# Edges of a graph attention layer in two groups, by the image of their source

## Chip, cores, metric

One core of a Trainium2 chip runs the whole program in one launch. The metric is the device time of a run in microseconds, as the median of several runs. Engine names: PE is the matmul engine, DVE the vector engine, ACT the scalar engine, POOL is GpSimd, SP issues transfers.

## What is computed

The input is 4 images of 64 x 64 tokens with 128 channels, 16,384 tokens in all. Two layers follow one another: windowed attention and an MLP, then dilated attention and a mixture of experts whose router is a graph attention over the 16,384 nodes. What the change touches is that router:

```python
x_flat = x.reshape(M, Dc)
h = (x_flat @ W_gat).reshape(M, HEADS, NUM_EXPERTS)       # 4 heads x 4 experts: a row of 16
a_src = (h * att_src).sum(-1); a_dst = (h * att_dst).sum(-1)
e = leaky_relu(a_src[src] + a_dst[dst], 0.2)               # per edge and head, self loops included
ee = exp(e - segment_max(e, dst)[dst])
alpha = ee / (segment_sum(ee, dst)[dst] + 1e-16)
agg = segment_sum(h[src] * alpha[:, :, None], dst)         # then layer norm, mean over heads, top 2 of 4
```

The drawn list has 524,288 edges with indices up to 32,768. An edge whose destination is not among the 16,384 nodes counts nowhere; an index of a source past the end means the last node, and such edges are only counted for each node. What is left is some 131,000 edges.

## The kernel before

**Sort.** One key per edge, destination above source, is sorted bitonically on DVE, with PE and ACT for the turned passes (`sort_dve`, `sort_pe`, `sort_act`); SP stores the sorted keys to DRAM as SK (line 1350). `search_dve` (1490) and `search_pe` find with one-hot matmuls the block in which each node's run of edges ends. `block_count_dve` gives V, the number of blocks of 16,384 edges (128 partitions, 2 chunks of 64 columns); here V is 8.

**Images.** Each of 4 images goes through `l0conv`, `l0ffn`, `l1conv` and `gat` on DVE, ACT and PE, in program order. `gat` stores for each token a row of 20 values (h and a_src) in T, and a_dst in ADT. Beside image 0 POOL fetches key blocks (885, 890) and DVE counts in them (`last_counts_dve` in the windows of `l0conv`, `pos_dve` after image 0): this gives each node's first and last edge position. Beside image 1 POOL fetches the sorted keys back (895). SP fills R with zeros past V (1012) before it comes to the loads of image 1 (1019). Beside images 1 to 3 POOL scatters a_dst to the first edge of each node (988), paced by DVE's steps.

**Edges.** After image 3 `edges_prep_dve` takes keys apart in passes over 4096 columns. Then the edge stage runs over 16 chunks: POOL gathers the source rows of a chunk with 64 indirect transfers (996), DVE runs segmented scans over them, a running softmax along each partition (936 to 953), ACT takes the exponential between (965) and stores the chunk's running values to R (967). ACT's queue has expert tiles in between: 4 per block, 2 ahead of each chunk (`edges_act`, `experts_act`), each a load of 512 tokens (1203), matmuls on PE (1221, 1225), 12 activations and a store of Y (1212). ACT takes the tiles and the exponential strictly in this order. Buffers are double: the gather of a chunk waits for the scans two chunks before.

**Tail.** `carry_dve` joins the partitions' ends and patches one row of R per partition (1001, 1003). Then POOL gathers each node's last row of R with 128 indirect transfers (1006), 64 for each half of the nodes. `node_dve` computes the router of a half, `mix_dve` weights the experts' outputs, and ACT stores the result.

**Order.** There is no planner: each engine's queue runs its program in order, and semaphores join them. Loops over blocks run to the largest number of blocks, 32, with a test of V in each turn.

Of the kernel before, what the change touches and what calls it, by code (L numbers as in the profile page):

```python
# [205 lines left out]
def l0conv_dve(dve,n,PSB,b,m):  # L206
# [559 lines left out]
def gat_act(act,n,PSB,b,d):  # L766
# [20 lines left out]
NCK=NODES//512; EPI=4; MIX=4; NH=NODES//128//2; HALFTMP=70*NH; TMP0=3840  # L787

def declare_nodes(nc,ctx,n,SA,m):
# [34 lines left out]
    n.RE=n.VPAD[:,0:3072].rearrange("p (t k) -> p t k",k=24)  # L824
# [8 lines left out]
    x=[n.SBR[:,0:2560],n.SBR[:,2560:5120],SA[:,12800:15360],SA[:,15360:17920]]  # L833
# [14 lines left out]
def last_counts_dve(dve,n,m,j):

    part=slice(j*LASTS,(j+1)*LASTS)  # L850
    gb=m.SA[:,0:8192].rearrange("p (t k) -> p t k",k=BLK)[:,part]
    dve.wait_ge(n.last_ld[j%2],16*LASTS*(j//2+1))
    dve.tensor_tensor(gb,gb,m.THI1[:,part].bitcast(f32).unsqueeze(2).to_broadcast((P,LASTS,BLK)),ALU.is_lt); dve.drain()
    dve.tensor_reduce(n.LAST[:,part],gb,AX.X,ALU.add).then_inc(n.last_in,1)
# [22 lines left out]
def pos_pool(pool,m,n,d):  # L877
# [794 lines left out]
```

## Time and profile before

| | us |
|---|---|
| median of 3 runs | 5412.57 (5407.06 to 5430.62) |
| the profiled execution, as a run | 5429.4 |
| its span, first to last instruction | 5427.6 |
| DVE busy | 3297.5 (61%) |
| PE busy | 2847.2 (52%) |
| POOL busy | 1575.3 (29%) |
| ACT busy | 1498.1 (28%) |
| sort and search | 0 to 1006 |
| images 0, 1, 2, 3 | 1006 to 3678, some 650 to 700 each |
| edge stage | 3678 to 5059 |
| tail | 5059 to 5428 |

Busy shares are means over the whole span, and the stages differ: DVE carries the sort, DVE and PE together the images, POOL the edge stage. The profile is of one execution, and its own time is 17 us above the median of the runs.

### The profile page before, as it was taken

What the parts mean: (1) busy time and instruction counts of PE and PEld (TensorE: products, weight loads), DVE (VectorE), ACT (ScalarE), POOL (GpSimd) and SP (SyncE); (2) the same over time, 40 slices, a digit from 0 to 9 for tenths busy, and PEclk for the clock granted to TensorE, in tenths of its full rate; (3) what the DMA queues carried; (4) which work ended last, traced back from release to release, by engine and by line L of the source; (5) the groups of instructions that cost most, each with busy time, mean ns of one, the idle gap of its engine ahead of it and who ended that gap; (6) DMA issues with size and microseconds to landing.
All of it is one profiled execution on the core that took longest, in us unless ns stands there. A gap on an engine that the chain in (4) does not pass through costs nothing.

```text
span 5427.6 us, 81310 instructions
## 1 busy us (share of the span) xinstructions
PE 2847.2 (52%) x31169; PEld 1736.0 (32%) x31171; DVE 3297.5 (61%) x6494; ACT 1498.1 (28%) x3919; POOL 1575.3 (29%) x1576
## 2 busy tenths in 40 slices
PE   0001111598775987779877898672344344344033
PEld 0001111476324863258522684231112111112023
DVE  9999999787586875768667686762101101101178
ACT  0000000365202762047520574111122222222000
POOL 0000000153260001100001000116777777777550
PEclk9996555798876998679976898766677677667566
DMA  3000000620003000020000200004122222222255
GB/s 106 0 0 0 0 0 0 249 86 13 10 21 69 4 9 8 1 51 4 2 1 1 36 4 1 1 32 47 44 52 53 51 52 53 51 52 52 59 158 182
DMA packets 231354, 218.80 MB, mean 40 GB/s; under 512 B 98940, under 2 KB 188456, under 8 KB 221928
## 3 DMA queue, kind: packets, MB, share of 16 engines
q1 hardware_dynamic: 102408, 109.88, 6.4%
q10 hardware_dynamic: 78336, 81.27, 5.1%
q0 software_dynamic: 50272, 22.93, 3.4%
q8 instruction: 237, 3.88, 0.3%
q14 instruction: 101, 0.83, 0.0%
HBM read 92.04 MB, written 121.39 MB: 39 GB/s over the span
## 4 chain that ended last, share of the span: by engine, by line
PE 30%; DVE 25%; POOL 20%; DVEq 10%; issue 10%; ACT 3%; DMA 2%; ACTq 0%; SPq 0%; POOLq 0%
POOL SA_ L996 18%; DVE SA_ L1372 4%; PE PSB L385 3%; DVE SA_ L1362 3%; PE PSB L699 3%; PE PSB L681 3%; PE PSB L355 2%; PE PSB L539 2%; DVEq L1459 2%; PE PSB L527 2%; PE PSB L395 2%; DVE SA_ L603 2%; PE PSB L369 2%; PE PSB L366 1%; DVEq L1468 1%
## 5 line engine op out<-in xcount | busy, mean ns | idle before, releaser
L996 POOL DMA_INDIRECT SA_<-s_T,GIX x1024 | 989.5, 966 | 312.0 <-issue 312.0
L1221 PE MATMUL PSB<-VPAD,EH 128*128 128x512 f32 x512 | 302.9, 758 | 839.1 <-DMA VPAD<-s_TNT 839.1
L939 DVE TENSOR_TENSOR XPAD<-SA_ 128x256 f32<-128x256 f32 x16 | 7.0, 438 | 1111.7 <-DMA SA_<-s_T,GIX 1111.7
L988 POOL DMA_INDIRECT s_AEXP<-fill,SIX x128 | 149.0, 1164 | 1534.6 <-DVE SA_ L600 1450.7
L1482 PE MATMUL PSB<-ident,SA_ 128*128 128x128 f32 x448 | 81.9, 364 | 850.1 <-DVE SA_ L1449 588.8
L885 POOL DMA_INDIRECT SA_<-s_SK,BLKI x128 | 146.6, 1146 | 1164.5 <-DVE BLKI L1521 1004.8
L1221 PEld LDWEIGHTS PSB<-VPAD,EH 128*128 128x128 f32 x512 | 123.0, 248 | 1018.3 <-DMA VPAD<-s_TNT 864.9
L306 ACT ACTIVATE PRX<-PSB,MX 128x144 f32<-128x144 f32 x1024 | 375.3, 380 | 231.8 <-DVE MX L224 231.6
L1482 PEld LDWEIGHTS PSB<-ident,SA_ 128*128 128x128 f32 x448 | 76.3, 196 | 855.4 <-DVE SA_ L1449 592.5
L1394 ACT ACTIVATE SA_<-PSB 128x256 f32<-128x256 f32 x112 | 42.9, 383 | 887.3 <-PE PSB L1482 885.1
L385 PE MATMUL PSB<-ident,PRX 128*72 128x128 f32 x2048 | 278.5, 280 | 14.5 <-DVE PRX L230 14.3
L600 DVE TENSOR_TENSOR SA_<-PSB,VPAD 128x512 f32<-128x512 f32 x288 | 194.5, 685 | 112.4 <-PE PSB L699 112.3
L1372 DVE TENSOR_TENSOR SA_<-SA_ 128x2048 f32<-128x2048 f32 (+1 forms) x124 | 254.3, 2051 | 8.2
L1373 DVE TENSOR_TENSOR SA_<-SA_ 128x2048 f32<-128x2048 f32 (+1 forms) x124 | 253.4, 2043 | 0.0
L1206 ACT ACTIVATE SA_<-PSB,PRX 128x512 f32<-128x512 f32 x256 | 175.9, 687 | 270.5 <-PE PSB L1221 270.5
L259 DVE COPY VPAD<-PSB 72x512 f32<-72x512 f32 x256 | 175.6, 686 | 105.6 <-PE PSB L385 104.0
L385 PEld LDWEIGHTS PSB<-ident,PRX 128*72 128x72 f32 x2048 | 208.7, 117 | 68.0 <-DVE PRX L230 34.4
L1225 PE MATMUL PSB<-SA_,EW 128*128 128x512 f32 x512 | 224.9, 592 | 0.0
L224 DVE TENSOR_REDUCE MX<-PSB 128x4 f32<-128x576 f32 x256 | 192.9, 754 | 45.0 <-PE PSB L369 44.4
L306 ACT ACTIVATION_READ_ACCUMULATOR PRX<-PSB,MX 128x1 f32 x1024 | 209.2, 204 | 0.0
L230 DVE TENSOR_TENSOR PRX<-PRX,RSM 128x576 f32<-128x576 f32 x256 | 194.2, 759 | 19.7 <-issue 0.9
L699 PE MATMUL PSB<-PRX,EXPN 32*128 32x512 f32 (+1 forms) x576 | 201.4, 873 | 5.5 <-DVE SA_ L600 2.8
(407 smaller groups left out, 6874.0 us busy)
## 6 DMA issues: line engine op xcount, KB each, us to landing
s_R<-zero SPq DMA_DIRECT2D x144, 256.0 KB
s_Y<-VPAD ACTq DMA_DIRECT2D x32, 1024.0 KB, 4.3
SA_<-s_T,GIX POOLq DMA_INDIRECT x1024, 2.4
SB_<-s_Y SPq DMA_DIRECT2D x16, 1024.0 KB, 5.3
SA_<-s_Y SPq DMA_DIRECT2D x16, 1024.0 KB, 7.4
s_R<-XPAD ACTq DMA_DIRECT2D x16, 768.0 KB, 4.0
s_AEXP<-zero SPq DMA_DIRECT2D x32, 256.0 KB, 3.0
SA_<-in_x SPq DMA_DIRECT2D x16, 512.0 KB, 8.7
```

The source lines that it names most:

```text
L224: dve.tensor_reduce(n.MX[:,w%2,:],PSB[:,0:2048].rearrange("p (j x) -> p j x",j=4)[:,:,0:144],AX.X,ALU.max,negate=True).then_inc(n.s_mx,1)
L230: dve.tensor_tensor(n.PR_[:,w%2,:,:],n.PR_[:,w%2,:,:],n.RSM[:,w%2,:].unsqueeze(2).to_broadcast((P,4,144)),ALU.mult).then_inc(n.s_nrm,1)
L306: last=act.activation(n.PR_[:,w%2,j,:],PSB[:,j*512:j*512+144],ACT.Exp,bias=n.MX[:,w%2,j:j+1],accum_out=n.SM[:,w%2,j:j+1])
L385: last=pe.transpose(PSB[0:72,o:o+P],n.PR_[:,w%2,j,72*g:72*g+72],ident)
L600: dve.tensor_tensor(rows(to),rows(PSB[:,bank*512:(bank+1)*512]),tap(n.VD,m,TAPS[j]),ALU.mult).then_inc(n.s_p2,1)
L699: pe.matmul(PSB[:,bank*512:(bank+1)*512],n.EXPN[32*g:32*g+w,k%4,:],n.AT[32*g:32*g+w,:],start=True,stop=True).then_inc(n.s_ep,1)
L996: pool.indirect_dma_start(out=n.G[:,s,c,:],out_offset=None,in_=d["T"],in_offset=IOA(ap=n.GIX[s][:,c:c+1],axis=0)).then_inc(n.gath[s],16)
L1206: act.activation(n.HM2[:,m,:],PSB[:,(m%4)*512:(m%4+1)*512],ACT.Gelu,bias=n.B1M[:,m:m+1]).then_inc(n.moe_ge,1)
L1221: pe.matmul(PSB[:,(m%4)*512:(m%4+1)*512],n.WM1[:,m//2,(m%2)*P:(m%2+1)*P],n.TNC[:,s,:],start=True,stop=True).then_inc(n.moe_h,1)
L1225: for f in range(2): last=pe.matmul(PSB[:,(4+e)*512:(5+e)*512],n.WM2[:,2*e+f,:],n.HM2[:,2*e+f,:],start=(f==0),stop=(f==1))
L1372: dve.tensor_tensor(x,a,b,ALU.min)
L1373: return dve.tensor_tensor(y,a,b,ALU.max)
```

## The change

The sorted key gets the source's image half above the destination, so that edges with a source in images 0 and 1 (group 0, "near") stand ahead of those with a source in images 2 and 3 (group 1, "far"). Each group has its own number of blocks, VA and VB, its own tables T0 and T1, scattered a_dst (AEXP0, AEXP1) and running values R0 and R1.

SP copies keys and sources of each group from the sorted list into padded rows per partition, with 512 transfers from DRAM to DRAM (`relay_sync`), ahead of the loads of image 1. The zero fill now covers AEXP and R of both groups and is issued at the start. Once T0 is stored, POOL gathers the near rows with 512 transfers during images 2 and 3, and parks them in DRAM (GA); it does not wait for DVE's steps there. The scatters of a_dst are done for both groups: 256 instead of 128.

After image 3 the near chunks run first: their keys, a_dst and parked rows come by SP's loads. Then the far chunks run with POOL's gathers. A chunk's compare and its search for the first run's end are done in the chunk, and `edges_prep_dve` goes. The near group has 2 expert tiles per block, the far group 6. The carry runs once per group. POOL gathers a row of R0 and one of R1 for each node, 256 transfers, and `node_dve` joins the two partial softmaxes. The counting beside windows takes place in images 0 and 1, for three lists of positions (near ends, far ends, edges from the last node), with a third one-hot pass in the search and `last_dve` after image 1.

Its core (the two blocks at the end are cut to the lines that set the order):

```diff
 def edges_pool(pool,n,d,tick,V):
...
-    pool.wait_ge(n.np_rdy,1)
-    for t in range(NT):
...
-        pool.indirect_dma_start(out=d["AEXP"],...).then_inc(n.ad_sc,16)
...
-    with pool.Fori(0,NCH//2) as i:
-        with pool.If(i<V): gather(i)
...
-    for t in range(NT):
-        pool.indirect_dma_start(out=n.RE[:,t,:],out_offset=None,in_=d["R"],...).then_inc(n.re_g[t//NH],16)
+def near_pool(pool,n,d,tick,V):
...
+    pool.wait_ge(n.t_st,64); pool.wait_ge(n.relay,RELAYS); pool.wait_ge(n.np_rdy,2)
...
+        for s in range(2):
+            pool.wait_ge(n.nst[s],i*16+16); pool.sem_inc(tick,1)
...
+            for c in range(CH):
+                pool.indirect_dma_start(out=n.GA[:,s,c,:],out_offset=None,in_=d["T0"],in_offset=IOA(ap=n.GIX[s][:,c:c+1],axis=0)).then_inc(n.gath[s],16)
+        for s in range(2):
+            pool.wait_ge(n.gath[s],i*(CH*16)+CH*16); pool.sem_inc(tick,1)
+            pool.dma_start(GD[:,bass.ds(i*P+s*CH,CH),:],n.GA[:,s]).then_inc(n.ga_st[s],16)
+            pool.dma_start(n.GIX[s][:,:],I[:,bass.ds(i*P+(P+s*CH),CH)]).then_inc(n.nst[s],16)
...
+def edges_pool(pool,n,d,tick,VA,VB):
+
+    scatter_pool(pool,n,d,0,True)
+    near_pool(pool,n,d,tick,VA)
+    scatter_pool(pool,n,d,1,False)
+    scatter_pool(pool,n,d,2,False)
...
+    scatter_pool(pool,n,d,3,False)
...
+    def first_end(g):
+        for s in range(2): pool.wait_ge(n.rst[s],VA*16+1 if g==0 else VA*16+VB*16+1); pool.sem_inc(tick,1)
+        pool.wait_ge(n.fe_rdy,g+1)
...
+    gather(0,0); first_end(0)
+    gather(0,1); first_patch(0)
+    with pool.Fori(1,NCH//2) as i:
+        with pool.If(i<VB):
+            for s in range(2): gather(i,s)
+    pool.wait_ge(n.fo_st,16)
+    ends(0,0,24)
+    pool.wait_ge(n.y_st,16*NCK+1)
+    first_end(1)
+    ends(0,24,48)
+    first_patch(1)
+    ends(0,48,NT)
+    pool.wait_ge(n.fo_st,32)
+    ends(1,0,NT)
...
 def edges_dve
...
+            dve.tensor_scalar(D,n.KC[:,s],KEYSHIFT,None,ALU.logical_shift_right)
...
+            dve.tensor_tensor(K,D[:,1:],D[:,0:CH],ALU.is_equal); dve.drain()
...
+            dve.scalar_tensor_tensor(out=n.KT[:,s],in0=K,scalar=BIG,in1=n.POS[:,:],op0=ALU.mult,op1=ALU.add)
...
+            dve.tensor_reduce(n.FEF[:,0:1],n.KT[:,s],AX.X,ALU.min)
...
 def edges_act
...
+    with act.Fori(0,NEAR) as i:
         with act.If(i<V):
             for s in range(2):
-                for q in range(2*s,2*s+2): experts_act(act,n,PSB,d,i,q)
+                for q in range(k//2*s,k//2*(s+1)): experts_act(act,n,PSB,d,base,i,k,q)
                 chunk(i,s)
...
+def relay_sync(sp,m,n,d):
+
+    sp.wait_ge(m.sk_st,32); sp.wait_ge(m.fill_done,FILLS); sp.wait_ge(m.v_rdy,1)
...
+    with sp.Fori(0,P) as p:
+        sp.dma_start(d["K0"][bass.ds(p*KPIT+KPAD0,COLS)],keys[bass.ds(p*VA*P,COLS)]).then_inc(n.relay,16)
+        sp.dma_start(d["I0"][bass.ds(p*IPIT,COLS)],srcs[bass.ds(p*VA*P,COLS)]).then_inc(n.relay,16)
...
+    sp.wait_ge(n.relay,RELAYS)
...
 block.sync
             image_loads(sp,n,d,0)
-            V=blocks(sp,m)
-            edges_sync_fill(sp,m,n,d,V)
+            VA,VB=relay_sync(sp,m,n,d)
             for b in range(1,IMGS):
                 image_loads(sp,n,d,b)
...
 block.vector
             for b in range(IMGS): image(b)
-            edges_prep_dve(dve,n,m.SA,V,ones,m.KV[:,1,:],m.PF[:,0:1])
-            edges_dve(dve,n,m.SA,V)
-            carry_dve(dve,n,PSB)
+            for g in range(2):
+                group_start_dve(dve,n,g,VA)
+                edges_dve(dve,n,g,VA,VB)
+                group_end_dve(dve,n,m,g)
+                carry_dve(dve,n,PSB,g)
             for h in range(2): node_dve(dve,n,m.SA,h); mix_dve(dve,n,PSB,h)
```

## Rows read from the trace of the kernel before

**Rows 1.** The page: its span, and the chain that ended last by line
```profile
span 5427.6 us, 81310 instructions
...
POOL SA_ L996 18%; DVE SA_ L1372 4%; PE PSB L385 3%; DVE SA_ L1362 3%; PE PSB L699 3%; PE PSB L681 3%; PE PSB L355 2%; PE PSB L539 2%; DVEq L1459 2%; PE PSB L527 2%; PE PSB L395 2%; DVE SA_ L603 2%; PE PSB L369 2%; PE PSB L366 1%; DVEq L1468 1%
```

**Rows 2.** Windows: length; PE, PEld, DVE, ACT, POOL busy us (instructions); clock, DMA, GB/s
```profile
2360.00:2661.00 301.00, 262.23 (x6315) 216.02 (x6316) 229.54 (x532) 207.00 (x714) 0.00 (x0) 0.94 0.08 12
...
3725.00:5060.00 1335.00, 509.26 (x998) 214.38 (x996) 172.38 (x574) 306.79 (x421) 1005.01 (x1040) 0.68 0.21 50
```

**Rows 3.** POOL's groups: busy us, mean ns | idle before, releaser
```profile
L996 POOL DMA_INDIRECT SA_<-s_T,GIX x1024 | 989.5, 966 | 312.0 <-issue 312.0
...
L885 POOL DMA_INDIRECT SA_<-s_SK,BLKI x128 | 146.6, 1146 | 1164.5 <-DVE BLKI L1521 1004.8 <-PE PSB L385 139.8 <-issue 19.9
```

**Rows 4.** Waits: who waited for whom, us in total, times, longest
```profile
DVE XPAD L939 <- DMA SA_<-s_T,GIX: 1111.7, 16, 75.3
```

**Rows 5.** Timeline of ACT, edge stage: start us, us, what [idle]
```profile
4001.58 0.36 ACTq L1203 DMA_DIRECT2D VPAD<-s_TNT  x1
...
4045.99 1.28 ACT L965 ACT_TABLE_LOAD   x1 [0.63 <-issue]
...
4075.07 0.63 ACT L965 ACTIVATE SB_<-SB_ 128x512 f32<-128x512 f32 x1 [27.80 <-DVE SB_ L946]
...
4083.52 0.36 ACTq L1203 DMA_DIRECT2D VPAD<-s_TNT  x1
```

**Rows 6.** Timeline of DVE in the same block
```profile
4071.56 0.43 DVE L939 TENSOR_TENSOR XPAD<-SA_ 128x256 f32<-128x256 f32 x1 [69.46 <-DMA SA_<-s_T,GIX]
...
4078.05 4.02 DVE L953 TENSOR_TENSOR_SCAN XPAD<-SB_,XPAD 128x64 f32<-128x64 f32 x16
```

**Rows 7.** Timeline of DVE: the sort's start, and the search
```profile
21.61 4.42 DVE L1428 TENSOR_TENSOR SA_<-SA_ 128x4096 f32<-128x4096 f32 x1
...
26.12 2.29 DVE L1429 TENSOR_SCALAR SA_<-SA_ 128x4096 int32<-128x4096 int32 x1
...
985.65 8.68 DVE L1503 TENSOR_TENSOR SA_<-iotab,DB 128x8192 bf16<-128x8192 bf16 x1
```

**Rows 8.** Timeline of DVE: one step of pos_dve's division
```profile
1680.72 0.35 DVE L1316 SCALAR_TENSOR_TENSOR QS<-NT,KV,QS 128x128 f32<-128x128 f32 x1
```

**Rows 9.** Windows: the 64 windows of image 0 and of image 1
```profile
1038.00:1335.40 297.40, 257.19 (x6230) 210.44 (x6229) 234.84 (x526) 195.16 (x689) 144.54 (x126) 0.94 0.29 100
...
1738.70:2008.50 269.80, 244.01 (x6229) 202.61 (x6227) 214.70 (x493) 194.21 (x690) 0.00 (x0) 0.96 0.01 3
```

**Rows 10.** Line 230, image 0 and 1: least/median/most ns, first and last start
```profile
L230 DVE TENSOR_TENSOR PRX<-PRX,RSM x64: 757/759/760, 1049.4 to 1313.4; 128x576 f32<-128x576 f32 x64
...
L230 DVE TENSOR_TENSOR PRX<-PRX,RSM x64: 757/759/760, 1750.0 to 1989.2; 128x576 f32<-128x576 f32 x64
```

**Rows 11.** Timeline where image 3 ends: SP's issues, POOL's first two scatters
```profile
3681.23 0.43 SPq L1037 DMA_DIRECT2D fill<-s_ADT  x1
...
3687.32 2.85 POOL L988 DMA_INDIRECT s_AEXP<-fill,SIX  x1 [67.33 <-DMA fill<-s_ADT]
...
3690.47 9.26 POOL L988 DMA_INDIRECT s_AEXP<-fill,SIX  x1 [0.31 <-issue]
```

**Rows 12.** Timeline of SP: the zero fill of R, and image 1's loads
```profile
1002.52 108.92 SPq L1012 DMA_DIRECT2D s_R<-zero  x144
...
1675.24 42.81 SPq L1019 DMA_DIRECT2D SA_<-in_x  x8
```

**Rows 13.** Timeline of the tail: last scans, carry, first-row patch, node step
```profile
5054.58 4.02 DVE L953 TENSOR_TENSOR_SCAN XPAD<-SB_,XPAD 128x64 f32<-128x64 f32 x16
...
5076.27 0.16 DVE L1065 TENSOR_TENSOR LCD<-LCD 128x1 f32<-128x1 f32 x1 [17.67 <-PE PSB L1100]
...
5084.50 1.16 POOL L1003 DMA_INDIRECT s_R<-FO,FEI  x1 [20.60 <-DVEq L1097]
...
5172.28 0.42 DVE L1135 TENSOR_TENSOR SA_<-VPAD,VAL 128x256 f32<-128x256 f32 x1 [85.11 <-DMA VPAD<-s_R,EIX]
```

More of the change, by code:

```diff
@@ L847 @@
-LASTS=8
[L848 to L854, printed above, removed]
+    shift_pe(pe,n,PSB,m,0,n.END[0],None)
+    shift_pe(pe,n,PSB,m,P,n.END[1],m.NAB[:,0:1]).then_inc(n.np_mm,1)
@@ new lines, in pos_dve, with counts_pool @@
+    dve.drain().then_inc(n.np_rdy,1)
+def counts_pool(pool,m,n,d,b,c):
+    for t in range(NT):
+        j=t//LASTS; o=j%8*LASTS+t%LASTS
+        if t>=2 or b: pool.wait_ge(n.s_tr,64*b+t//2)
+        if (b or j>=2) and t%LASTS==0: pool.wait_ge(n.last_in,16*b+j-1)
+        pool.indirect_dma_start(out=m.SI[:,o*BLK:(o+1)*BLK],out_offset=None,in_=d["SK"],in_offset=IOA(ap=m.BLKI[:,c,t:t+1],axis=0)).then_inc(n.last_ld[j%2],16)
+def pos_pool(pool,m,n,d):
+    pool.wait_ge(m.blk_rdy,3); pool.wait_ge(m.sk_st,32)
+    counts_pool(pool,m,n,d,0,1)
@@ L1035, in edges_sync @@
     for e in range(4): sp.dma_start(n.B2M[:,e:e+1],d["b2m"][e,:].rearrange("(c a) -> c a",a=1)).then_inc(n.moe_w,16)
[L1036 to L1044 removed]
+    GD=d["GA"].rearrange("(p c) k -> p c k",p=P)
@@ new lines, in edges_sync, with sources @@
+    A=[d[f"AEXP{g}"].rearrange("(p c) k -> p c k",p=P) for g in range(2)]; I1=d["I1"].rearrange("(p c) -> p c",p=P)
+    def sources(i,s): sp.dma_start(n.GIX[s][:,:],I1[:,bass.ds(i*P+s*CH,CH)]).then_inc(n.gst[s],16)
+    for s in range(2):
+        sp.wait_ge(n.ga_st[s],VA*16); sp.sem_inc(tick,1)
+        sp.wait_ge(n.nst[s],VA*16+16); sp.sem_inc(tick,1)
+        sources(0,s)
+    for g in range(2):
+        sp.dma_start(n.TBN[:,g*NH:(g+1)*NH,:],d[f"T{g}"].rearrange("(t p) c -> p t c",p=P)).then_inc(n.tbn_ld,16)
@@ new lines, in edges_sync @@
+    with sp.Fori(0,NCH//2) as i:
+        with sp.If(i<VA):
+            for s in range(2):
+                streams(0,i,s)
+                sp.dma_start(n.G[:,s],GD[:,bass.ds(i*P+s*CH,CH),:]).then_inc(n.ga_ld[s],16)
+    row_starts(1)
+    for s in range(2): streams(1,0,s)
+    with sp.Fori(1,NCH//2) as i:
+        with sp.If(i<VB):
+            for s in range(2):
+                sp.wait_ge(n.gath[s],VA*(CH*16)+i*(CH*16)); sp.sem_inc(tick,1)
+                sources(i,s)
+                streams(1,i,s)
@@ L1212, in experts_act, with experts_pe @@
     act.dma_start(d["Y"][:,bass.ds(j*2048,2048)],n.YB).then_inc(n.y_st,16)
-def experts_pe(pe,n,PSB):
-    pe.wait_ge(n.moe_w,112)
-    with pe.Fori(0,NCK//EPI) as i:
-        for q in range(EPI):
-            j=i*EPI+q; s=q%2
+def experts_pe(pe,n,PSB,g):
+    if g==0: pe.wait_ge(n.moe_w,112)
+    k=EPI[g]; base=0 if g==0 else NEAR*EPI[0]
+    with pe.Fori(0,NEAR) as i:
+        for q in range(k):
+            j=i*k+(base+q); s=q%2
             pe.wait_ge(n.moe_in,j*16+16)
@@ L1533, in search_pe @@
-    for q in range(NBLK): last=pe.matmul(PS[4][:,0:P],m.LO[:,q,:],m.EQ1[:,q,:],start=(q==0),stop=(q==NBLK-1))
-    last.then_inc(m.oh_mm,1)
+    pe.matmul(PS[7][:,0:2],m.ones[:,:],m.PV[:,0:2],start=True,stop=True).then_inc(m.oh_mm,1)
+    for c in range(3):
+        if c: pe.wait_ge(m.oh_rdy,2+c)
+        for q in range(0,NBLK,4): pe.matmul(PS[2*c],m.onesb[:,:],m.EQ[c][:,q:q+4,:],start=(q==0),stop=(q==NBLK-4))
+        if c==0: pe.wait_ge(m.oh_rdy,2)
+        for q in range(NBLK): last=pe.matmul(PS[2*c+1][:,0:P],m.LO[:,q,:],m.EQ[c][:,q,:],start=(q==0),stop=(q==NBLK-1))
+        last.then_inc(m.oh_mm,1)
@@ L1612, in _ @@
             for b in range(IMGS): image(b)
-            edges_act(act,n,PSB,d,blocks(act,m))
-            carry_act(act,n,d)
+            VA,VB=blocks(act,m,0),blocks(act,m,1)
+            for g in range(2):
+                edges_act(act,n,PSB,d,g,VA,VB,m.fill_done)
+                carry_act(act,n,g)
             for h in range(2): node_act(act,n,m.SA,h); mix_act(act,n,out,m.tick,h)
```

548 lines of the change are left out of this document (284 added, 264 removed).

## The prediction

> **What bounds the kernel now.** I read the page first (span, chain), then the windows by stage, then POOL's groups and the waits, and last the timeline of one round of the edge stage and of the tail. The profiled execution has a span of 5427.6 us [rows 1] and took 5429.4 us as a run; the median of the runs shown is 5412.6, so 17 us are taken off at the end. The chain's largest single line is L996, the gather of source rows, with 18% [rows 1]. The windows show where: in 3725 to 5060 POOL is busy 1005 of 1335 us while every other engine is under 40% busy, and beside the first part of image 2 POOL is busy 0 us [rows 2]. One gather takes 0.966 us plus 312.0/1024 = 0.305 us of issue, so 1024 of them take 989.5+312.0 = 1302 us; they are 8 blocks of 2 chunks of 64, and one chunk takes 81.3 us [rows 3]. DVE waits for them 16 times, 1112 us in all [rows 4]. So POOL's queue ends last in the edge stage; ACT and DVE fit under it.
>
> **What the change takes from that stage.** The edge list has 65,445 edges with a source in images 0 and 1 and 65,502 in images 2 and 3 (counted from the inputs, both under 4 x 16,384), so 4 + 4 blocks: no block is added. 512 gathers move beside images 2 and 3, where POOL is idle; 512 stay behind them. If POOL alone still counted, 651 us would go. It does not: the parked half must still be computed, in line behind image 3, and the far half then has ACT as its bound.
>
> **ACT's round.** In the present stage ACT issues an expert tile's load at 4001.58, after two tiles begins its table load for the exponential at 4045.99 (1.28 us), has the exponential at 4075.07 and the next tile's load at 4083.52 [rows 5]. Two tiles and the table take 45.7 us; a tile is (45.7-1.7)/2 = 22.0, table and its gap 1.7, exponential to next tile 8.45. DVE's front of a chunk starts at 4071.56, 3.5 us ahead of the exponential, its scans end at 4082.07, 7.0 us after it began [rows 6]. A near round has one tile: 22.0+1.7+8.45 = 32.1 us. A far round has three: 66+1.7+8.45 = 76.2 us, close under POOL's 81.3. The new small DVE steps of a chunk (shift, compare, three on positions, a minimum; 3 us by the 0.43 us steps there) lie in the tile's time.
>
> **The near half, on the path.** Its first exponential needs image 3's scatters. SP issues their load at 3681.23 and POOL begins at 3687.32, 6.1 us later [rows 11]; I take 6.1 us for each transfer that something waits for. Load 6.1, 2 + 32 transfers of 1.27 us for this group 43, row starts 6.1, the chunk's three streams 6.1, DVE's front 3+3.5: 3681.2+67.8 = 3749. Today's first scatters took up to 9.26 us beside the long DVE passes of edges_prep [rows 11]; these passes go. Queued behind are the 32 scatters of the other group and its first chunk of gathers, both done long before the near half is. Seven more rounds and the scans: 3749+225+7 = 3981 (N).
>
> **From near to far.** At the end DVE runs through the loop's empty turns: 24 of them from 5058.60 to 5076.27, 0.74 us each; there are 28 now, so 20.6 us, in both groups. The carry takes 8.2 us (5076.27 to 5084.50) [rows 13]. ACT waits in it and starts its far tiles at N+29. POOL waits too: after the first far chunk it must see the near rows stored. From N+22 it gathers chunk 2, from about N+107 (its buffer is freed by ACT's first far round) the other six, ending at N+594.
>
> **The far half.** ACT: N+29+8x76.2-1.45 = N+637. POOL: N+594, landing and DVE's 10.5 us, N+607. ACT is late by 30 us; so the last scan ends at 3981+637 = 4618, against 5058.6 today: 441 us less. If tiles run 10% faster POOL is the bound and 30 us more go.
>
> **The tail grows.** Today node half 0 starts at 5172.28, 113.7 us after the last scan: loop, first-row fix, 64 row-end gathers [rows 13]. Now each node needs two rows: of 128 near row ends 24 go under the last chunk, the other 104 come ahead of the 64 far ones, 104 x 1.27 = 132 us more; the longer loop adds 2.9, and some 10 us of carry and patch now lie under the first of the 104: 113.7+132+2.9-10 = 239 us. So 125 us come back. node_dve has some ten more steps for two groups: 0.42 and 1.2 us each, 4.5 us a half, 9 us. The mix is unchanged.
>
> **The front.** Sort: one pass more with two sources (4.42), one with one (2.29), one for the stored sources (2.29). Search: a second count (priced as a pass, 4.42) and a third one-hot pass (8.68) with its matmuls behind it as now: 22 us in all [rows 7]. pos_dve does its division chain for two groups, 20 steps of 0.2 to 0.35 with gaps: 8 us [rows 8]. The counting beside windows moves into image 1 too: the 64 windows take 297.4 us with it in image 0 and 269.8 without in image 1, DVE 20.1 busier: 27.6 us [rows 9]. last_dve with its matmuls: 15 such small steps, 6 us. Sum 64 us on the path. Off it: the zero fill grows from 176 to 448 transfers of 256 KB; at 108.92/144 = 0.756 us [rows 12] 339 us, under the 870 us of sort left; without that cover the 339 us would be on the path.
>
> **Images 2 and 3 beside POOL.** 512 near gathers and 128 scatters for images 1 and 2 run there unpaced. Beside image 0's windows such a transfer took 1.146+0.305 = 1.45 us [rows 3]: 640 x 1.45 = 928, of the 1300 us from 2360 on. No row has the four trips of the parked rows out and of the next indices in; up to 93 us each they delay nothing, I take 15. What it does to DVE: the multiplication L230, two inputs in SBUF, has 757/759/760 ns (least, median, most) both beside image 0's gathers and in image 1 without them [rows 10]. I take 0; the bound above is image 0's 27.6 less the 20.1 of busy counting, 7.5 us an image, 15 in all; below, nothing speeds up.
>
> The Trainium skill speaks against this part ("SBUF — State Buffer", section "SBUF: two separate sides"): GpSimd and VectorE share a port pair as an exclusive lock, and a GpSimd-issued DMA that takes some 620 ns alone took some 3100 ns beside a copy on VectorE. By that figure the 640 transfers would take some 2200 us, an estimate, and the near rows would come 900 us late. The trace agrees as to who loses (POOL's 9.26 us row) but beside the images it shows a mean of 1.146 us.
>
> **Sum.** -441 + 125 + 9 + 64 = -243 us: a run of 5429.4-243 = 5186, and from the median 5412.6-243 = 5170.
>
> **Rivals.**
> (a) SP's relay is late, and the kernel slower. relay_sync stands in SP's queue ahead of image 1's loads, issued today at 1675.24 [rows 12] and then at about 1700. From about 1022 it issues 512 small transfers and waits for all. At the 0.756 us of rows 12 they end at 1410. They are from DRAM to DRAM, with addresses worked out in registers, and no row has that. The slack ends at 678/512 = 1.32 us each; every 0.1 us beyond costs 51 us, and past 1.32+243/512 = 1.79 us each the kernel is slower than before: at 2.0 us 5170+348 = 5518.
> (b) POOL starves beside the images. The lock works against POOL as in the 9.26 us row. Up to 1240/640 = 1.94 us a transfer nothing is late; each 0.1 us more costs 64 us; at 2.32 the gain is gone, at 2.1 us the time is 5272. For it: the 9.26 us row; against: the 1.45 us.
> (c) The rounds do not overlap: ACT comes to each chunk before DVE's front and streams are done, and 7 us stand in line in each of 16 rounds: 112 us, 5282. Against: 22 us of tile are ahead of every chunk.
> (d) The change doesn't take a block off POOL's edge stage (five blocks in a group): one more costs 2 x 32 us near or 2 x 76 far, 5234 or 5322. The counts speak against it, by 91 and 34 edges.
>
> **How the numbers follow.** Forecast 0.74, with a range of its own from 5120 (POOL-bound far half, 20 us less at the front) to 5210 (15 us in the images, 25 us in waits not seen). (a) 0.08, half of it slower; (b) 0.09, half slower; (c) 0.08; (d) 0.01. The range 5105 to 5285 leaves out most of (a) and (b) and reaches to (c). A measurement can tell about 0.5%, 27 us. Faster by more: the forecast, (c), (d) and a part of (a) and (b), 0.86; within: 0.04; slower: 0.10.
>
> **What would show it.** POOL busy from about 2390 to 3350 with gathers under 1.5 us and L230 at 759 ns still: (b) falls. SP's last relay transfer ahead of the pos step of image 0: (a) falls. Near exponentials 32 us apart, far ones 76, with POOL idle some 130 us ahead of the near group's end and done 30 us before ACT at the far end. After the last scan 239 us to the first node step. Wrong would be: image 1 starting late, near gathers still running when image 3 ends, rounds well above 32 and 76, or images 2 and 3 longer than today by more than 15 us in all.

## The result, and the profile after

The changed kernel takes 5169.9 us (median of 4 runs, 5163.7 to 5197.5), the kernel before beside it 5409.8 (5398.9 to 5430.6): a ratio of 0.9559, with a 95% interval from 0.9523 to 0.9594. The forecast was 5170. The profiled run took 5164.7 us.

The page of the changed kernel, its span, the chain by engine, and three groups (busy us, mean ns | idle before, releaser), against [rows 1, 3, 4]:

```profile
span 5163.2 us, 85472 instructions
...
PE 40%; DVE 29%; DVEq 11%; issue 6%; ACT 5%; DMA 5%; POOL 4%; ACTq 1%; SPq 0%; POOLq 0%
...
L1022 POOL DMA_INDIRECT SA_<-s_T,GIX x512 | 509.3, 995 | 162.0 <-issue 154.8
L1043 POOL DMA_INDIRECT SA_<-s_T,GIX x512 | 503.4, 983 | 156.1 <-issue 156.1
...
L973 DVE TENSOR_TENSOR SB_<-SA_,SB_ 128x1024 f32<-128x1024 f32 x16 | 19.6, 1226 | 551.4 <-ACT SB_ L990 551.4
```

The gather line is gone from the head of the chain: POOL holds 4% of it. The 1024 gathers are now 512 near ones (L1022, 0.995+0.302 = 1.30 us each) and 512 far ones (L1043, 0.983+0.305 us). DVE's wait for gathers, 1112 us in 16 pieces [rows 4], became a wait of 551 us for ACT's exponential (L973 behind L990).

Windows of images 2 and 3 (columns as in [rows 2]):

```profile
2419.00:3075.00 656.00, 532.57 (x7264) 339.93 (x7264) 471.53 (x1132) 284.70 (x846) 484.37 (x494) 0.84 0.17 26
3075.00:3728.00 653.00, 527.49 (x7242) 335.10 (x7240) 455.95 (x1068) 278.61 (x833) 167.15 (x165) 0.84 0.08 12
```

POOL's timeline where it waits, the idle time ahead of each row in brackets:

```profile
3740.97 1.00 POOL L1037 DMA_INDIRECT AD<-s_ADT,D  x1 [430.57 <-DMA fill<-s_ADT]
...
4043.64 0.94 POOL L1047 DMA_INDIRECT FE<-s_R,FEI  x1 [130.63 <-DVE FEI L939]
...
4687.04 0.94 POOL L1047 DMA_INDIRECT FE<-s_R,FEI  x1 [35.29 <-DVE FEI L939]
```

POOL, which had 35 us of scatters beside each of these images before, now works 484 and 167 us beside the two and is then idle for 430.57 us until image 3's scatter rows come. It is idle for 130.63 us ahead of the near group's first-row gather (L1047), the prediction's 130, and for 35.29 us ahead of the far one, after the last gathers and 24 near row ends.

SP's timeline: the relay's first transfer and the last of the four small loads behind it, the loads of images 1 and 2, image 3's loads (issued when image 1 is done), image 3's scatter rows; answers to [rows 11, 12]:

```profile
1022.34 0.67 SPq L1431 DMA_DIRECT2D s_K<-s_SK  x1
...
1540.51 0.34 SPq L1439 DMA_DIRECT2D LK<-s_K  x1
...
1702.01 48.28 SPq L1073 DMA_DIRECT2D SA_<-in_x  x8
...
2416.49 5.99 SPq L1073 DMA_DIRECT2D SA_<-in_x  x4
...
3736.56 0.36 SPq L1084 DMA_DIRECT2D fill<-s_ADT  x1
```

ACT's timeline: near exponentials 1, 2 and 8, the first far tile's load, far exponentials 1 to 3 and 8, and between 2 and 3 the store of rows and the next tile's load; answers to [rows 5]:

```profile
3797.49 0.63 ACT L990 ACTIVATE SB_<-SB_ 128x512 f32<-128x512 f32 x1 [25.36 <-DVE SB_ L971]
...
3828.48 0.63 ACT L990 ACTIVATE SB_<-SB_ 128x512 f32<-128x512 f32 x1
...
4015.35 0.63 ACT L990 ACTIVATE SB_<-SB_ 128x512 f32<-128x512 f32 x1
...
4050.97 0.37 ACTq L1271 DMA_DIRECT2D VPAD<-s_TNT  x1
...
4117.27 0.63 ACT L990 ACTIVATE SB_<-SB_ 128x512 f32<-128x512 f32 x1
...
4193.38 0.63 ACT L990 ACTIVATE SB_<-SB_ 128x512 f32<-128x512 f32 x1
...
4200.55 0.36 ACTq L992 DMA_DIRECT2D s_R<-XPAD  x1
...
4209.00 0.37 ACTq L1271 DMA_DIRECT2D VPAD<-s_TNT  x1
...
4275.23 0.63 ACT L990 ACTIVATE SB_<-SB_ 128x512 f32<-128x512 f32 x1
...
4664.38 0.63 ACT L990 ACTIVATE SB_<-SB_ 128x512 f32<-128x512 f32 x1
```

DVE's timeline: the last scans of either group and what comes after the loop, then the first node step; answers to [rows 13]:

```profile
4018.33 4.01 DVE L978 TENSOR_TENSOR_SCAN XPAD<-SB_,XPAD 128x64 f32<-128x64 f32 x16
...
4042.92 0.21 DVE L938 TENSOR_SCALAR FEM<-FEM,FEW 128x1 f32<-128x1 f32 x1 [20.58 <-issue]
...
4667.36 4.02 DVE L978 TENSOR_TENSOR_SCAN XPAD<-SB_,XPAD 128x64 f32<-128x64 f32 x16
...
4686.32 0.21 DVE L938 TENSOR_SCALAR FEM<-FEM,FEW 128x1 f32<-128x1 f32 x1 [14.95 <-issue]
...
4900.85 0.43 DVE L1201 TENSOR_TENSOR SA_<-SA_,PEM 128x256 f32<-128x256 f32 x1 [203.04 <-DMA VPAD<-s_R,EIX]
```

From these rows each term of the sum can be measured:

| term | predicted, us | measured, us |
|---|---|---|
| sort and search (to DVE's first step of image 0) | 22 | 1031.4-1009.3 = 22.1 |
| image 0 (to image 1's loads) | 0 | 26.8-22.1 = 4.7 |
| image 1, with `pos_dve`'s division chain at its head | 8+27.6+6 = 41.6 | 714.5 for 691.5: 23.0 |
| images 2 and 3 | 0 (0 to 15) | 1320.1 for 1311.0: 9.1 |
| scatter load to first exponential | 67.8 | 3797.5-3736.6 = 60.9 |
| 7 near rounds | 7 x 32.1 = 225 | 217.9 (31.1 each) |
| near end to first far tile | 29 | 4051.0-4022.3 = 28.6 |
| first far tile to last scan | 637-29 = 608 | 4671.4-4051.0 = 620.4 |
| last scan to first node step | 239 | 4900.9-4671.4 = 229.5 |
| both node halves and mix | +9 | 262.3 for 255.3: +7.0 |

(The 26.8 is 1702.0-1675.2, between the issues of image 1's loads. Both kernels issue these ahead of the division chain, [rows 8] against [rows 12], so its 8 us count with image 1. In the kernel before, 691.5 is 1675.2 to 2366.75, and 1311.0 runs from there to 3677.74, where SP got past the same wait.) The profiled run ended 21 us under the 5186 that were forecast for it: the terms' misses add up to -18, and 3.5 us come from SP's scatter load, which now goes ahead of the weight loads. The median agrees to 0.1 us because 17 us were taken off for the profiled run of before and the profiled run of after lies 5 us under its median. That much agreement is chance; single terms missed by up to 19 us and made up for one another.

### The profile page after: what moved, and what is told of

Same layout as the page of the kernel before. It is cut to its first block, busy times and chain, and to the rows that moved or that the text cites. A ratio compares the mean times of both kernels' runs of the same rounds, so it can differ in the third digit from the quotient of the medians.

```text
span 5163.2 us, 85472 instructions
## 1 busy us (share of the span) xinstructions
PE 2859.8 (55%) x31261; PEld 1762.4 (34%) x31264; DVE 3352.1 (65%) x6725; ACT 1502.6 (29%) x3922; POOL 1967.2 (38%) x1949
## 4 chain that ended last, share of the span: by engine, by line
PE 40%; DVE 29%; DVEq 11%; issue 6%; ACT 5%; DMA 5%; POOL 4%; ACTq 1%; SPq 0%; POOLq 0%
PE PSB L1290 6%; DVE SA_ L1468 5%; PE PSB L1294 4%; PE PSB L384 3%; DVE SA_ L1458 3%; DMA VPAD<-s_TNT 3%; PE PSB L698 2%; PE PSB L368 2%; PE PSB L354 2%; ACT PRX L305 2%; DVE SA_ L602 2%; PE PSB L538 2%; DVEq L1559 2%; PE PSB L680 2%; POOL SA_ L1053 2%
## 5 line engine op out<-in xcount | busy, mean ns | idle before, releaser
L912 POOL DMA_INDIRECT SA_<-s_SK,BLKI x256 | 292.6, 1143 | 1424.7 <-DVE BLKI L1616 1025.9
L1022 POOL DMA_INDIRECT SA_<-s_T,GIX x512 | 509.3, 995 | 162.0 <-issue 154.8
L1043 POOL DMA_INDIRECT SA_<-s_T,GIX x512 | 503.4, 983 | 156.1 <-issue 156.1
L1582 PE MATMUL PSB<-ident,SA_ 128*128 128x128 f32 x448 | 82.0, 365 | 858.3 <-DVE SA_ L1549 596.1
L1290 PE MATMUL PSB<-VPAD,EH 128*128 128x512 f32 x512 | 295.3, 741 | 392.1 <-DMA VPAD<-s_TNT 392.1
L1011 POOL DMA_INDIRECT s_AEXP<-fill,SIX x256 | 266.4, 1041 | 337.2 <-DVE SA_ L599 240.1
L973 DVE TENSOR_TENSOR SB_<-SA_,SB_ 128x1024 f32<-128x1024 f32 x16 | 19.6, 1226 | 551.4 <-ACT SB_ L990 551.4
L1290 PEld LDWEIGHTS PSB<-VPAD,EH 128*128 128x128 f32 x512 | 120.5, 243 | 565.5 <-DMA VPAD<-s_TNT 417.1
L384 PE MATMUL PSB<-ident,PRX 128*72 128x128 f32 x2048 | 279.1, 280 | 27.6 <-DVE PRX L230 27.4
L224 DVE TENSOR_REDUCE MX<-PSB 128x4 f32<-128x576 f32 x256 | 193.3, 755 | 74.2 <-PE PSB L368 70.9
L1316 PE MATMUL PSB<-ident,SA_ 128*128 128x128 f32 x256 | 51.1, 383 | 325.1 <-DVE SB_ L1327 301.3
L1294 PE MATMUL PSB<-SA_,EW 128*128 128x512 f32 x512 | 224.9, 592 | 0.0
```

The lines of the kernel that those rows point to most:

```text
L224: dve.tensor_reduce(n.MX[:,w%2,:],PSB[:,0:2048].rearrange("p (j x) -> p j x",j=4)[:,:,0:144],AX.X,ALU.max,negate=True).then_inc(n.s_mx,1)
L384: last=pe.transpose(PSB[0:72,o:o+P],n.PR_[:,w%2,j,72*g:72*g+72],ident)
L912: pool.indirect_dma_start(out=m.SI[:,o*BLK:(o+1)*BLK],out_offset=None,in_=d["SK"],in_offset=IOA(ap=m.BLKI[:,c,t:t+1],axis=0)).then_inc(n.l ...
L1011: pool.indirect_dma_start(out=d[f"AEXP{g}"],out_offset=IOA(ap=n.SIX[g][:,t:t+1],axis=0),in_=n.ADN[:,t,:],in_offset=None,bounds_check=4096* ...
L1022: pool.indirect_dma_start(out=n.GA[:,s,c,:],out_offset=None,in_=d["T0"],in_offset=IOA(ap=n.GIX[s][:,c:c+1],axis=0)).then_inc(n.gath[s],16)
L1043: pool.indirect_dma_start(out=n.GF[:,s,c,:],out_offset=None,in_=d["T1"],in_offset=IOA(ap=n.GIX[s][:,c:c+1],axis=0)).then_inc(n.gath[s],16)
```

## The experiments

Ratios are to the kernel before, timed beside each. 0.01 of it is 54 us.

**Do the near gathers cost images 2 and 3 anything?**

```diff
-            for c in range(CH):
+            for c in range(0,CH,8):
                 pool.indirect_dma_start(out=n.GA[:,s,c,:],...).then_inc(n.gath[s],16)
...
```

> Leaves out seven of eight of the near gathers (columns 0, 8, 16, ... of each chunk are fetched, the others keep old data), so 64 are left of 512; all else stands. From SP's issue of image 2's first load to SP's issue of image 3's scatter rows the kernel before takes 3677.7-2366.8 = 1311 us and the changed one 3736.6-2416.5 = 1320 us. Theory of the prediction: the gathers beside images 2 and 3 cost those images nothing, so the stretch stays at 1320 and the run at about 5165 us. Rival: the 9 us are the price of POOL's 512 transfers, so the stretch falls back to about 1311 and the run to about 5156. The edge stage is the same in both: near exponentials 31 us apart, far ones 78.

What that text calls image 2's first load is image 3's, issued when image 1 is done; the stretch is the same. SP's two issues:

```profile
2442.70 6.22 SPq L1073 DMA_DIRECT2D SA_<-in_x  x4
...
3764.68 0.36 SPq L1084 DMA_DIRECT2D fill<-s_ADT  x1
```

1322.0 us with 64 gathers, 1320.1 with 512; over the changed kernel's profile and eight further ones with the same code in that stretch it is 1317 to 1331. So POOL's gathers are not what the images lost, and the term of 0 stands for them; the scatters and the parked rows' trips were left in. The one run took 5189.8 us at a mean granted clock of 0.772; a run of the changed kernel at 0.773 took 5197.5.

**Is the tail POOL's queue?** Near row ends are moved to where POOL waits.

```diff
-    gather(0,0); first_end(0)
-    gather(0,1); first_patch(0)
+    gather(0,0); gather(0,1)
+    first_end(0); first_patch(0)
+    pool.wait_ge(n.fo_st,16)
+    ends(0,0,56)
...
-    pool.wait_ge(n.fo_st,16)
-    ends(0,0,24)
+    ends(0,56,104)
     pool.wait_ge(n.y_st,16*NCK+1)
     first_end(1)
-    ends(0,24,48)
     first_patch(1)
-    ends(0,48,NT)
+    ends(0,104,NT)
```

> Moves work in POOL's queue only: the second far chunk is gathered before the near group's end, where POOL was idle for 130 us; 56 near row ends come right after the near first-row fix, where POOL then waits for ACT's first far round; 48 more come behind the last far gathers, and 24 stay behind the last scan (104 before). Theory: the tail is POOL's queue, so 80 row ends less at 1.25 us take 100 us off the 229.5 us from the last scan to the first node step (to about 130), near and far rounds stay at 31 and 78 us, and the run comes to about 5165-100 = 5065 us. Rival: row ends in the middle of the far half delay the gathers that ACT needs (POOL ended only some 50 us ahead of ACT's last exponential), far rounds grow to POOL's 82 us and up to 56 x 1.25 = 70 us of the gain are given back: about 5135.

Measured: 0.9380 (0.9340 to 0.9421), 5081.8 us. POOL's timeline:

```profile
4066.98 0.98 POOL L1053 DMA_INDIRECT SA_<-s_R,EIX  x1 [1.40 <-DMA s_R<-FO,FEI]
...
4138.51 1.07 POOL L1043 DMA_INDIRECT SA_<-s_T,GIX  x1 [0.30 <-issue]
...
4630.43 0.95 POOL L1053 DMA_INDIRECT SA_<-s_R,EIX  x1 [2.35 <-issue]
...
4699.21 0.94 POOL L1047 DMA_INDIRECT FE<-s_R,FEI  x1 [7.39 <-DVE FEI L939]
```

DVE's timeline, last scans and first node step:

```profile
4679.53 4.01 DVE L978 TENSOR_TENSOR_SCAN XPAD<-SB_,XPAD 128x64 f32<-128x64 f32 x16
...
4820.65 0.43 DVE L1201 TENSOR_TENSOR SA_<-SA_,PEM 128x256 f32<-128x256 f32 x1 [110.72 <-DMA VPAD<-s_R,EIX]
```

The 56 row ends (from 4066.98) end ahead of the third far gather chunk (from 4138.51), 48 more follow the last gather (4630.43), and POOL still waits 7.39 us for the far first row. From the last scan's end (4683.5) to the first node step are 137.1 us in place of 229.5; far exponentials stay 75.2 and 81.8 us apart. The tail is POOL's queue; nothing of the gain came back.

**Then by node halves.** Node half 0 needs only the first 64 row ends of either group:

```diff
     pool.wait_ge(n.fo_st,32)
-    ends(1,0,NT)
+    ends(1,0,NH)
+    ends(0,104,NT)
+    ends(1,NH,NT)
```

> POOL's queue as in the run with early row ends, and after the far first-row fix the order is: far row ends of node half 0 (64), the last 24 near row ends, far row ends of half 1 (64). Theory: half 0 needs only near rows 0 to 63 (fetched in the far half) and far rows 0 to 63, so 24 x 1.25 = 30 us more go from the last scan to the first node step (137 to 107 us); half 1 gets its 88 row ends beside the 131 us that half 0 and its mix take: 88 x 1.25 = 110 fit. So 30 us below the run with early ends: about 5052 us. Rival: half 1 now waits for its rows, and 10 to 30 us of it come back.

Measured: 0.9341 (0.9307 to 0.9374), 5067.3 us.

```profile
4689.02 4.02 DVE L978 TENSOR_TENSOR_SCAN XPAD<-SB_,XPAD 128x64 f32<-128x64 f32 x16
...
4804.90 0.43 DVE L1202 TENSOR_TENSOR SA_<-SA_,PEM 128x256 f32<-128x256 f32 x1 [85.41 <-DMA VPAD<-s_R,EIX]
```

111.9 us from the last scan, 25 less than in the run before (last scans and first node step above); the first exponentials of the two node halves are 132.7 us apart, 131.7 in the run before, so half 1 lost 1 us. The two intervals of the ratio overlap; the trace decides this one.

**Whose are the near and the far rounds?** Two tiles in every round:

```diff
-EPI=(2,6)
+EPI=(4,4)
```

> Two expert tiles in every round of both halves, in place of one near and three far; the same 32 tiles in all. Theory: ACT's tiles set both halves now. Near rounds go from 31 to 31+22 = 53 us, 8 x 22 = 176 more; far rounds of ACT would be 56, so the far half falls under POOL's 82 us a chunk and ends some 609 us after the near end in place of 649: 40 us less. Sum +136: about 5301 us, with DVE waiting for gathers in the far half. Rival 1: the far half is POOL's already and its 78 us are gathers, so it loses nothing: +176, 5341. Rival 2: near rounds are set by their streams and scans and the tile lies beside them: near +0 to +100, so 5125 to 5225.

Measured: 0.9794 (0.9750 to 0.9837), 5306.8 us. ACT's timeline, two near and three far exponentials:

```profile
3860.99 0.63 ACT L990 ACTIVATE SB_<-SB_ 128x512 f32<-128x512 f32 x1
...
3917.49 0.63 ACT L990 ACTIVATE SB_<-SB_ 128x512 f32<-128x512 f32 x1
...
4553.54 0.63 ACT L990 ACTIVATE SB_<-SB_ 128x512 f32<-128x512 f32 x1 [21.52 <-DVE SB_ L971]
...
4635.14 0.63 ACT L990 ACTIVATE SB_<-SB_ 128x512 f32<-128x512 f32 x1 [27.96 <-DVE SB_ L971]
```

Near rounds are 54.8 us on the mean, far rounds 81.5 with ACT waiting 21 to 28 us for DVE, which waits for gathers; the far half ends 607.6 us after the near end (theory 609). So ACT's tiles set both halves of the changed kernel, and POOL is next in the far one, some 40 us behind. Most of a tile is not ACT's own work, as two rows of the changed kernel's page show:

```profile
L1290 PE MATMUL PSB<-VPAD,EH 128*128 128x512 f32 x512 | 295.3, 741 | 392.1 <-DMA VPAD<-s_TNT 392.1
...
L1274 ACT ACTIVATE SA_<-PSB,PRX 128x512 f32<-128x512 f32 x256 | 176.1, 688 | 266.6 <-PE PSB L1290 266.6
```

PE waits for the tile's load and ACT for PE's matmuls. A tile's 12 activations are 12 x 0.69 = 8.3 of its 22 to 24 us. Of the far half's stretch of the chain that ended last (4050 to 4671), PE's two matmul lines L1290 and L1294 hold 62% and the tiles' loads 16%; ACT's queue only fixes where in the round a tile stands.

**The wait inside a tile.** ACT loads the next tile at the start of this one; each of the two buffers has a semaphore of its own:

```diff
     act.wait_ge(n.moe_ys,j*4+1)
-    act.dma_start(n.TNC[:,s,:],d["TNT"][:,bass.ds(j*512,512)]).then_inc(n.moe_in,16)
+    act.dma_start(n.TNC[:,1-s,:],d["TNT"][:,bass.ds(j*512+512,512)]).then_inc(n.moe_in[1-s],16)
...
```

> ACT issues the load of expert tile j+1 at the start of tile j (into the other of the two tile buffers), in place of tile j's own load there; the arithmetic is the same. In the changed kernel ACT stands 7.5 us idle at each tile's start for that load. Theory: ACT's tiles set both halves, so a tile goes from 22 to about 15.5 us; near rounds go from 31 to 24.5 us (8 x 6.5 = 52 less); far rounds of ACT would be 58, under POOL's 82 a chunk, so the far half ends 609 us after the near end in place of 649, as it did with two tiles in a far round: 40 less. Sum -92: about 5075 us, with DVE waiting for gathers in the far half. Rival 1: near rounds are set by the streams and scans that a chunk needs, the load's wait is hidden, and only the far half gains: about 5125. Rival 2: PE's matmuls set the tile: 22 us stay, no change.

Measured: 0.9442 (0.9411 to 0.9472), 5117.4 us, 63 us by the ratios: between the theory and its first rival.

```profile
3831.24 0.63 ACT L990 ACTIVATE SB_<-SB_ 128x512 f32<-128x512 f32 x1
...
3857.75 0.63 ACT L990 ACTIVATE SB_<-SB_ 128x512 f32<-128x512 f32 x1
...
4352.86 0.63 ACT L990 ACTIVATE SB_<-SB_ 128x512 f32<-128x512 f32 x1 [20.48 <-DVE SB_ L971]
...
4434.44 0.63 ACT L990 ACTIVATE SB_<-SB_ 128x512 f32<-128x512 f32 x1 [27.63 <-DVE SB_ L971]
```

Near rounds fell to 26.1 us, 5.0 less and not 6.5 (35 us, not 52); the far half became POOL's, 81.6 us a chunk, and ended 609 us after the near end, 40 less, as expected. Some 6 us went in the tail, where 24 near row ends now came ahead of the far first row. In the near rounds some 13.6 us of a tile's matmuls are left on the chain.

**Empty turns.** DVE's and ACT's loops over chunk pairs turn 4 times; the other 28 turns stand behind one branch:

```diff
-    with dve.Fori(0,NCH//2) as i:
-        with dve.If(i<(VA,VB)[g]): chunks(i)
+    V=(VA,VB)[g]
+    with dve.Fori(0,NEAR) as i:
+        with dve.If(i<V): chunks(i)
+    with dve.If(V>NEAR):
+        with dve.Fori(NEAR,NCH//2) as i:
+            with dve.If(i<V): chunks(i)
...
```

> The loops of DVE and ACT over chunk pairs go to 4 turns, and the other 28 turns are entered only if a group has more than 4 blocks, which it has not here. Theory: after the near group DVE runs through 28 empty turns, 20.6 us (0.74 each), and after the far group 15.0 us (0.53 each), both with every engine waiting; 28.6 us from the near end to the first far tile become about 9, and the tail loses 14: 33 us less, about 5132. Rival: ACT's own empty turns (0.46 us each, 13 us) and its table load end last once DVE is quick, and 15 us at most are gained: about 5150.

Measured: 0.9521 (0.9487 to 0.9554), 5158.5 us, 21 by the ratios, whose intervals overlap; the trace decides. From the last near to the first far exponential 82.2 us in place of 101.9; from the last far one to the first node step's exponential 229.0 in place of 239.8. The second is short of the loop's 15 us, since another wait comes up, POOL's for the store of the last rows:

```profile
4671.06 1.02 POOL L1052 DMA_INDIRECT FE<-s_R,FEI  x1 [18.65 <-DMA s_R<-XPAD]
```

**The far turn's end.** ACT's far loop is written out:

```diff
-    with act.Fori(0,NEAR) as i:
-        with act.If(i<V):
+    def turn(i):
+        with act.If(V>i):
...
+    if g==0:
+        with act.Fori(0,NEAR) as i: turn(i)
+    else:
+        for i in range(NEAR): turn(i)
```

> ACT's far loop is written out as four turns in place of a loop of four; near loop and all other engines as in the changed kernel. There far exponentials come 75.1 us apart inside a turn and 81.8 across the end of a turn, where ACT stands 8.45 us between the issue of the rows' store and the next tile's load (0.6 inside a turn; 1.25 at the end of a near turn). Theory: the far half is ACT's, so what ACT loses at a turn's end counts in full; without the loop these 8.45 us go to about 1, all far exponentials come 75 us apart, and the far half ends 3 x 7 = 21 us earlier, as the prediction's 76.2 us a round had it: about 5145 us. Rival 1: the 8.45 us belong to the code of a turn and not to the loop, and stay. Rival 2: they go, but POOL's gathers end last then: half of it.

Measured: 0.9516 (0.9483 to 0.9549), 5158.8 us, 23 by the ratios, whose intervals overlap; here too the trace decides.

```profile
4192.88 0.63 ACT L990 ACTIVATE SB_<-SB_ 128x512 f32<-128x512 f32 x1
...
4267.95 0.63 ACT L990 ACTIVATE SB_<-SB_ 128x512 f32<-128x512 f32 x1
...
4342.98 0.63 ACT L990 ACTIVATE SB_<-SB_ 128x512 f32<-128x512 f32 x1
```

All far exponentials are 75.0 to 76.1 us apart; from store to next tile's load 0.4 to 0.9 us at every place. From the last near to the last far exponential are 628.3 us in place of 649.0: 20.8 less, with every other stretch as it was. The 8.45 us were the loop's turn.

**The relay's slack.** The 512 transfers are done a second time, to four tensors of their own:

```diff
+    with sp.Fori(0,P) as p:
+        sp.dma_start(d["KX0"][bass.ds(p*KPIT+KPAD0,COLS)],keys[bass.ds(p*VA*P,COLS)]).then_inc(n.relay,16)
...
-RELAYS=16*4*P
+RELAYS=16*8*P
```

> The relay of sorted keys and sources is done twice, the second time to four tensors that nobody reads: 1024 transfers of 16 KB in place of 512. Measured once they take 1022.3 to 1537.1, 1.005 us each, and image 1's loads are issued at 1702.0. Theory of the prediction's rival (a): there is slack up to 1.32 us a transfer and then the path moves one to one: the relay ends near 1022+1024x1.005 = 2051, image 1's loads come near 2055, 353 us later, and the run takes about 5165+353 = 5518 us. Rival: SP's issue is set by the transfers in flight and not by their number, or image 1 starts without its loads, so the shift is under 250 us.

Measured: 5473.4 us in one run. The relay ends at 2031 and image 1's loads follow:

```profile
2034.74 27.29 SPq L1073 DMA_DIRECT2D SA_<-in_x  x8
```

332.7 us late; but image 1 then ends after 694.0 us in place of 714.5, since steps of image 0 that come behind the release of that load (DVE's division chain, here from 1706 on) were done in the wait. The first exponential is 307 us late, not 353: the 1024 transfers took 0.985 us each and ended 20 us sooner than expected, and those steps took up about as much again. So rival (a) is real, and the change stays clear of it: its own relay ends at 1537, 165 us ahead of the load.

**Counting in image 1.**

```diff
-    if b<2: counts_dve(dve,n,m,b,15)
+    if b==0: counts_dve(dve,n,m,b,15)
...
-    pool.wait_ge(n.np_rdy,1)
-    counts_pool(pool,m,n,d,1,2)
```

> Leaves out the counting of far run ends beside image 1's windows, its 128 gathers on POOL and 16 steps on DVE (the last-key corrections then use zeros). All else stands. Theory (the prediction's term of 27.6 us): image 1, from SP's issue of its load to that of image 2's, takes 714.5 us in the changed kernel and 691.5 in the kernel before; it falls by 20 to 28 us to about 690, and the run to about 5140 us. Rival: the counting lies in time that DVE has spare, and the 23 us are the clock's (the same stretch took 714 to 728 us in the other runs): it falls by less than 8 us.

Measured: 0.9525 (0.9491 to 0.9559), 5161.9 us, 18 by the ratios, whose intervals overlap. (What that text calls image 2's load is image 3's here too.) The stretch of image 1 is 695.0 us in place of 714.5, but it varies from 714 to 729 over the other profiles. The 64 windows in it vary less: from the first to the last start of L230 they take 238.6 us in place of 261.8 (261.6 to 264.5 in eight others). So the counting costs 23 us, not 27.6.

**All together:** tiles ahead, short loops, and POOL's order by halves (40 near row ends behind the near fix, 16 behind the last gather, 8 behind the far first row). Beside the diffs above:

```diff
+    ends(0,0,40)
...
+    ends(0,40,56)
     pool.wait_ge(n.y_st,16*NCK+1)
     first_end(1)
+    ends(0,56,64)
     first_patch(1)
     pool.wait_ge(n.fo_st,32)
     ends(1,0,NH)
+    ends(0,64,NT)
     ends(1,NH,NT)
```

> Three edits of the runs before together: tile loads one tile ahead; short loops of DVE and ACT; POOL's queue with both first far chunks gathered ahead of the near first-row fix, 40 near row ends right behind it, 16 behind the last far gather, 8 behind the far first row, and the row ends by node half (64 far ones of half 0, then 64 near and 64 far ones of half 1). The result is computed as before. Theory: near half 35 us shorter (26.1 us a round); near end to the first far tile 9 us in place of 28.6; POOL gathers the third far chunk as soon as ACT's first far round frees its buffer, some 62 us after the near end, then 6 chunks of 82 us, so the last scan comes 566 us after the near end in place of 649; from there to the first node step about 97 us in place of 229.5; half 1 waits some 29 us for its 128 row ends. Sum -35-83-132+29 = -221: about 4945 us. Rival: the gains are in one another's way, POOL is the bound from the near end to half 1 and what ACT gains is lost there, so no more than the 100 us of the early and sorted row ends is left: about 5065 us.

Measured: 0.9167 (0.9119 to 0.9215), 4976.4 us, the best version. Its profiled run was 4981.1 us.

```profile
4569.79 4.02 DVE L978 TENSOR_TENSOR_SCAN XPAD<-SB_,XPAD 128x64 f32<-128x64 f32 x16
...
4681.07 0.42 DVE L1210 TENSOR_TENSOR SA_<-SA_,PEM 128x256 f32<-128x256 f32 x1 [84.61 <-DMA VPAD<-s_R,EIX]
...
4847.89 0.42 DVE L1210 TENSOR_TENSOR SA_<-SA_,PEM 128x256 f32<-128x256 f32 x1 [34.82 <-DMA VPAD<-s_R,EIX]
```

The last scan comes 574 us after the near end (expected 566), the first node step 107.3 us later (97), and half 1 waits 34.8 us for its rows (29): three terms longer by 6 to 10 us each. POOL's queue has no gap above 3.3 us from the near group's first-row patch (4016) to the last row end of half 1, and ACT waits for it from the fourth far exponential on.

## Why the prediction held, step by step

- **What bounded it, and what goes:** right. POOL's queue left the path, and as the prediction said the half that moved comes back as ACT's rounds in line behind image 3. There are 8 near and 8 far chunks, so rival (d) falls.
- **ACT's round:** the near round is right (31.1 for 32.1; one more tile costs 23.7, taken as 22.0). Rival (c) falls with it: of the 16 exponentials only the first waits for DVE (25.36 us). "ACT as its bound" holds for the order of ACT's queue; the time of a tile is its load's and PE's.
- **The far half:** the step "N+29+8x76.2-1.45 = N+637" failed by 12 us. The far exponentials came 75 to 76 us apart inside a turn and 81.8 across the end of one. The exponential-to-next-tile step of 8.45 us [rows 5] is 15.6 at the end of a far turn; the written-out loop, with 75 us for all rounds but one, shows that these 7 us are the loop's. More readings of the old trace would not have told it: the step is there 7.9 to 8.1 us inside a turn and 8.4 to 8.7 at its end, 15 times. Inside a far turn the forecast was 1 us a round too high, which hid part of the miss.
- **POOL's alternative:** right. With ACT quick, the far half ended 607.6 and 609 us after the near end; the prediction had 607.
- **Near start:** 60.9 for 67.8. "6.1 us for each transfer that something waits for" was too much: the scatter rows took 3736.56 to 3740.97, 4.4 us, and the row starts 2.4 (3785.46 to 3787.86).
- **Near to far:** right, 28.6 for 29, and the short loops took 19.7 of it away.
- **The tail:** the mechanism is right, and early row ends gave back 92 us of it; the size was 9.5 too large. The far group's empty turns took 14.95 us for 20.6, and the row ends 1.25 us each for 1.27 (3 us over 168).
- **The front:** sort and search are right (22.1 for 22), and so is the division chain (from the issue of image 1's loads to DVE's step behind the chain 16.0 us for 9.1, so 6.9 for 8). The 4.7 us in image 0 had no term. Image 1 as a whole was over-sized, 23.0 for 41.6, the largest miss of the sum. Of this the counting is 4.6 (23 for 27.6): the row pair [rows 9] compared image 0 with image 1, which differ in more than the counting (with it in both, L230's windows take 269.5 and 261.8 us in the changed kernel). The rest is open, as this stretch varies by 14 us over profiles with the same code.
- **Images 2 and 3:** POOL is late for nobody there and the images do not feel the number of its gathers, so (b) falls: gathers and scatters ran from 2438 to 3310, forecast 2390 to 3350. The Trainium skill ("SBUF — State Buffer", section "SBUF: two separate sides") has some 3100 ns for a GpSimd-issued DMA beside a VectorE copy. The trace does not bear out the 900 us made of it: a near gather took 0.995 us on the mean and 1.53 at most, 1.30 with its issue, beside a DVE that is 72% busy in image 2 (471.5 of 656 us). Yet the images took 9 us more (6 to 20 over the profiles, against a single profile of the kernel before), with 64 gathers as with 512. DVE's reduction L224 waits longer for PE in each image: 17 us in place of 10 in image 2, 18 for 10 in image 3, but also 22 for 15 in image 0, where no near gather runs. The granted clock over the two images is not lower (0.84 for 0.82). Why is open; it was not tried.

## What to carry to other kernels

When a bound queue is halved, the next bound can be read from one of its rounds in the old trace: near rounds came within 1 us so. But a loop that the change writes anew can have a price that the old one had not: the end of a far turn cost 7 us more than any turn's end before, and only the new trace shows it. A queue that is idle while it waits for a buffer or a group's end is where the work that a change adds to the tail belongs: moving row ends there, and only the half that the next stage needs ahead of the rest, took off 118 us where the change had added 116 (229.5 for 113.7 [rows 13]). Loops with a fixed count of turns cost their empty turns on the path wherever a group ends: 19.7 us at the near end, 10.8 of some 14 in the tail.

## What the runs showed that I had not expected

The same loop code cost two prices. DVE's 28 empty turns took 20.58 us after the near group and 14.95 after the far one; with the short loops 1.0 of either is left, so a turn is 0.70 and 0.50 us. At the end of a full turn ACT stood 1.25 us between the rows' store and the next tile's load in the near group and 8.45 in the far one, with two or three tiles a round alike, and 0.4 to 0.9 without the loop. The Trainium skill ("Runtime: NRT & Kernel Launch", section "Instruction fetch mechanics") says that a taken branch to a page of code outside the window that is loaded stalls on its fetch, and that unrolling avoids this. The written-out loop agrees; that a fetch is what ACT waits for, no row shows, nor why the near turn is spared.
